# Three in-place masks, counts loaded by the chunk and biases as spare matmul partitions in a four-layer graph network

**Trace summary.** One profiled execution on the slowest core, in us unless ns is written; L12 is line 12 of the kernel. 1 busy time (PEld: TensorE's weight loads), 2 busy tenths in 40 slices (PEclk: granted clock), 3 DMA queues, 4 the chain that ended last, 5 costly groups with the idle time before them and its releaser, 6 DMA issues.

```text
span 1944.5 us, 30783 instructions
## 1 busy us (share of the span) xinstructions
PE 1816.2 (93%) x9905; PEld 1670.2 (86%) x9905; DVE 1255.6 (65%) x2272; ACT 774.9 (40%) x1487; POOL 319.4 (16%) x307
## 2 busy tenths in 40 slices
PE   6999989999999999999799999999999999999995
PEld 5887578988897898888799999699979999999994
DVE  6786659576857867695788457359815687343354
ACT  1334245444544554463345323234412454333221
POOL 1010024103310421240011102103300012000012
PEclk8999899999999999999899999999999999999997
DMA  3554211541172136112232223221102223021032
GB/s 82 155 141 119 75 42 39 116 120 31 58 137 70 39 79 148 41 49 106 96 103 88 79 68 124 68 83 55 32 13 98 60 88 114 6 72 40 7 100 95
DMA packets 105476, 152.54 MB, mean 78 GB/s; under 512 B 46373, under 2 KB 69065, under 8 KB 104587
## 3 DMA queue, kind: packets, MB, share of 16 engines
q1 hardware_dynamic: 96875, 119.61, 20.6%
q0 software_dynamic: 8480, 31.49, 7.5%
HBM read 113.34 MB, written 37.74 MB: 78 GB/s over the span
## 4 chain that ended last, share of the span: by engine, by line
PE 52%; DVE 16%; DMA 9%; issue 8%; ACT 3%; DVEq 1%; SPq 0%; ACTq 0%; POOL 0%; PEldq 0%
PE ps L2246 13%; PE ps L2307 10%; PE ps L2215 8%; PE ps L2384 8%; PE ps L2111 7%; DMA c_in<-counts_dram 6%; DVE tb L1780 4%; DMA mask_in<-masks_dram 3%; DVE tb L1773 3%; PE ps L2093 2%; DVE p_lo L1786 2%; PE ps L2173 1%; DVE junk L1686 1%; ACT p_hi L1223 1%; DVE ev L1909 1%
## 5 line engine op out<-in xcount | busy, mean ns | idle before, releaser
L2307 PE MATMUL ps<-p_hi,h_hi 125*128 125x418 f32 x840 | 281.0, 363 | 29.3 <-DVE p_lo L1786 12.0
L2307 PE MATMUL ps<-p_hi,h_lo 125*128 125x418 f32 x840 | 273.5, 354 | 0.0
L2307 PE MATMUL ps<-p_lo,h_hi 125*128 125x418 f32 x660 | 233.5, 354 | 0.0
L2384 PE MATMUL ps<-h_hi,p_hi 125*125 125x384 f32 (+1 forms) x800 | 194.3, 344 | 22.2 <-ACT p_hi L1156 9.2
L2246 PE MATMUL ps<-w_hi,ys_hi 128*125 128x384 f32 x600 | 205.2, 342 | 4.6 <-PE ps L2384 1.8
L1217 ACT ACTIVATE tb<-tb,s 125x418 f32<-125x418 f32 (+1 forms) x224 | 129.4, 586 | 191.4 <-DVE tb L1773 191.2
L2246 PE MATMUL ps<-w_lo,ys_hi 128*125 128x384 f32 x600 | 204.6, 341 | 0.0
L2246 PE MATMUL ps<-w_hi,ys_lo 128*125 128x384 f32 x600 | 204.1, 340 | 0.0
L865 POOL TENSOR_TENSOR acc<-acc,tb 125x418 f32<-125x418 f32 x135 | 166.5, 1233 | 200.5 <-DVE tb L1780 191.7
L2307 PEld LDWEIGHTS ps<-p_hi,h_hi 125*128 125x128 f32 x840 | 159.0, 189 | 45.4 <-DVE p_lo L1786 16.7
L2384 PE MATMUL ps<-h_lo,p_hi 125*125 125x384 f32 (+1 forms) x800 | 192.0, 341 | 0.0
(11 more groups left out here) (199 smaller groups left out, 3384.7 us busy)
## 6 DMA issues: line engine op xcount, KB each, us to landing
c_in<-counts_dram SPq DMA_DIRECT2D x180, 102.1 KB
mask_in<-masks_dram SPq DMA_DIRECT2D x60, 305.2 KB
ws<-in_L_gnn_W_dram SPq DMA_DIRECT2D x46, 384.0 KB, 3.5
c_in<-counts_dram SPq DMA_DIRECT2D x200, 61.0 KB
heads_dram<-add POOLq DMA_DIRECT2D x30, 375.0 KB, 5.7
y_dram<-ev POOLq DMA_DIRECT2D x30, 375.0 KB, 4.5
ev<-y_dram SPq DMA_DIRECT2D x30, 375.0 KB
ev<-in_x_dram SPq DMA_DIRECT2D x20, 375.0 KB
```

The source lines that it names most:

```text
L2307: last = pe.matmul(ps[:, first_bank(fb, c) + f, 0:TW], h_view((h_hi, h_lo)[a], width)[:, s, f * 128:(f + 1) * 128], (p_hi, p_lo)[b][:, s % ...
L2384: last = pe.matmul(ps[:P, bank + 2 * r + j, 0:w], (p_hi, p_lo)[a][:, s % RING, r * P:(r + 1) * P], h_view((h_hi, h_lo)[b], D)[:, s, j * HA ...
```

**Old kernel.**

| | before |
|---|---|
| time, median of 3 (lowest to highest) | 1938.31 us (1936.06 to 1941.87) |
| profiled execution, its own time / its span | 1946.49 us / 1944.5 us |
| PE busy | 1816.2 us (93%) |
| DVE busy | 1255.6 us (65%) |
| ACT busy | 774.9 us (40%) |
| POOL busy | 319.4 us (16%) |
| share of the chain that ended last: PE, DVE, DMA | 52%, 16%, 9% |
| of it `c_in<-counts_dram` and `mask_in<-masks_dram` | 6%, 3% |
| first product of L0's first head, 206 to 276 us: PE busy | 59.98 of 70 us, granted clock 0.85 |
| PE's wait at L2215 for DVE's queue (L1501) | 3.1 us in 2 places |

**Task.**

```python
edge_index = jnp.stack([src, dst])
x = _layernorm(x + _L0_gnn_ref(x, edge_index, ...))   # two GATs: 4 heads of 512, elu, then 1 head of 768
x = _layernorm(x + _L1_gnn_ref(x, edge_index, ...))   # one GCN
x = _layernorm(x + _L2_gnn_ref(x, edge_index, ...))   # two GATs of 768, relu between
x = _layernorm(x + _L3_gnn_ref(x, ..., edge_index))   # two GCNs of 768, relu between
...
# GAT: h = x @ W; e = leaky_relu(as[src] + ad[dst]); softmax of e over the edges of each dst
#      out[dst] = sum alpha * h[src]; + bias
# GCN: h = x @ W; out[dst] = sum dinv[src] * dinv[dst] * h[src]; + bias   (self loops included)
```

**Change tried.**

- A third mask buffer; the masked maximum writes its product over the mask instead of into a scratch tile, and the first head's maxima and first tiles come one product earlier.
- TensorE waits for W1's low part by thirds of the contraction instead of for all of it.
- The ring `p_hi`/`p_lo` no longer lies over W1, so the first tile of a head is split without waiting for the head's last product.
- In a GCN's `along`, one transfer loads the counts of a whole chunk (two buffers).
- The statistics of a finished chunk are put behind three tiles instead of one.
- The bias of layers 1 and 3 goes into the aggregation as two further contraction partitions (high and low) of the last tile against the square root of the degree; layer 0's bias is what the running sum of the heads is filled with. GpSimd's addition of the bias stays in layer 2 only.

```diff
+MASKS = 3
...
-                hold(sp, maxed, 2 * n["mp"] + 2 * i + r + 1)
-                sp.dma_start(mask_in[r][:], masks_dram[ds(2 * i + r, 1)].rearrange("t p n -> (t p) n")
-                             ).then_inc(mask_ld[r], 16)
+                hold(sp, maxed, 2 * n["mp"] + max(t, 2))
+                sp.dma_start(mask_in[t % MASKS][:], masks_dram[t]).then_inc(mask_ld[t % MASKS], 16)
...
-                nc.vector.tensor_tensor_reduce(out=junk[:], in0=x_row[:P, :], in1=mask_in[r][:] if loaded is None else loaded, scale=1.0, scalar=NONE,
+                nc.vector.tensor_tensor_reduce(out=loaded, in0=x_row[:P, :], in1=loaded, scale=1.0, scalar=NONE,
...
+                    for i in range(2):
+                        sp.dma_start(root_dram[i].rearrange("(t p) -> p t", p=P), root_parts[:, i, :].bitcast(F32),
+                                     allow_slow_non_contiguous=True).then_inc(root_stored, 16)
...
+                def chunk_of_counts(c):
+                    sp.wait_ge(p_low, n["tile"] + max(c - 1, 0) * T + RING)
+                    g = n["cc"] + c
+                    sp.dma_start(c_all[:, g % 2, :, :], C_T[:, :, c * BW:(c + 1) * BW]).then_inc(c_chunk[g % 2], 16)
+
+                def roots(c):
+                    sp.wait_ge(tile_used, n["tile"] + c * T + RING)
+                    sp.dma_start(p_tall[P:P + 2, (T - 1) % RING, 0, 0:BW].bitcast(F32), root_dram[:, c * BW:(c + 1) * BW]).then_inc(root_in, 16)
...
-                residual(0)
+                if layer == 2:
+                    residual(0)
...
+                act.wait_ge(b2_in, 32)
+                nc.scalar.activation(bias_hi2[:], bias_in2[:], ACT.Copy).then_inc(b2_high, 1)
                 graph_blocks_unrolled(block)
...
                 def last():
-                    act.wait_ge(gemm_done, n["q"] + T + 2)
-                    if not first:
-                        high(n, 0, TW)
+                    high(n, 0, TW)
                     finish(T - 1, 1)
...
                     if c and s == chunk_ends(kind) + 1:
-                        statistics(c - 1, 4 * ((c - 1) % 2))
+                        joined(c - 1, 4 * ((c - 1) % 2))
+                    if c and s == chunk_ends(kind) + 2:
+                        statistics(c - 1, 0)
                     if c and s == chunk_ends(kind) + 3:
+                        statistics(c - 1, 1)
+                    if c and s == chunk_ends(kind) + 4:
                         normalised(c - 1)
...
-                hold(pe, w1_low, W1_PIECES * (hd + 1))
...
+                        if t == 0 and k % (KD // W1_PIECES) == 0:
+                            hold(pe, w1_low, W1_PIECES * hd + k // (KD // W1_PIECES) + 1)
...
-                                    for j, w in enumerate((HALF, HALF + 2)):
+                                    for j, w in enumerate((HALF, HALF + 2) if kind == "gat" else (HALF, HALF)):
+                                        if kind == "gcn" and s == T - 1 and a == 0:
+                                            tile, h = p_tall[0:P + 2, s % RING, 0, :], h_tall[b][0:P + 2, s * HW:(s + 1) * HW]
```

More of the change, by code:

```diff
@@ L74 @@
 SOURCE_BANKS, X_BANKS, Y_BANKS = (0, 1, 2), (0, 1, 2), (3, 5, 7)
-MAX_FIRST = {0: 2, 1: 2, 2: 1, 3: 2, 4: 1, 5: 2}
+MAX_FIRST = {0: 2, 1: 2, 2: 2, 3: 1, 4: 2, 5: 1}
+MASKS = 3
+MASK_LOADS = [len(range(j, T, MASKS)) for j in range(MASKS)]
 def late(kind):
@@ L130, in build @@
         h_at = place[0]
-        h_hi = at("h_hi", [P, T * HW], F32R)
+        h_hi_tall = at("h_hi", [128, T * HW], F32R)
         h_lo_at = place[0]
-        h_lo = at("h_lo", [P, T * HW], F32R)
-        w_at = place[0]
+        h_lo_tall = at("h_lo", [128, T * HW], F32R)
+        h_tall, h_hi, h_lo = (h_hi_tall, h_lo_tall), h_hi_tall[0:P], h_lo_tall[0:P]
+        p_at = place[0]
+        p_tall = at("p_tall", [128, RING, 2, TW], F32R)
+        p_hi, p_lo = p_tall[0:P, :, 0, :], p_tall[0:P, :, 1, :]
+        heads_at = p_at + (2 * TW * 4 + 31) // 32 * 32
         w_hi = at("w_hi", [128, KD * D], F32R)
         w_lo = at("w_lo", [128, KD * D], F32R)
-        p_hi = at("p_hi", [P, RING, TW], F32R)
-        p_lo = at("p_lo", [P, RING, TW], F32R)
+        w_end = place[0]
         x_row_at = place[0]
@@ L175, in build @@
         eps_col = at("eps_col", [P, 1], F32)
+        root_parts = at("root_parts", [P, 2, T], F32R)
         params = at("params", [1, 4], I32)
         assert place[0] <= nc.sbuf_usable_end, (place[0], nc.sbuf_usable_end)
-        w2 = [at(f"w2_{part}", [128, KH, HW], F32R, offset=w_at + i * KH * HW * 4) for i, part in enumerate(("hi", "lo"))]
-        w1 = [at(f"w1_{part}", [128, KD * HID], F32R, offset=w_at + 2 * KH * HW * 4 + i * KD * HID * 4)
+        w2 = [at(f"w2_{part}", [128, KH, HW], F32R, offset=heads_at + (T * N * 2 + 31) // 32 * 32 + i * KH * HW * 4) for i, part in enumerate(("hi", "lo"))]
+        w1 = [at(f"w1_{part}", [128, KD * HID], F32R, offset=heads_at + i * KD * HID * 4)
               for i, part in enumerate(("hi", "lo"))]
[L183 to L189, removed]
+        assert 2 * KD * HID * 4 <= T * N * 2 and heads_at + (T * N * 2 + 31) // 32 * 32 + 2 * KH * HW * 4 <= w_end
+        masks_all = at("masks_all", [P, T, N], BF16, offset=heads_at)
+        w1_rows = at("w1_rows", [128, KD, HEADS * HID], F32, offset=heads_at)
+        assert heads_at + KD * HEADS * HID * 4 <= w_end
         w1_turned = at("w1_turned", [128, 2, 8, 128], F32, offset=tb_at)
@@ L215, in build @@
         dots_out = at("dots_out", [128, D // 2], F32, offset=bias_at)
-        junk = at("junk", [P, N], BF16, offset=tb_at)
-        mask_in = [at(f"mask_in{i}", [P, N], BF16, offset=tb_at + 2528 * (i + 1)) for i in range(2)]
+        mask_in = [at(f"mask_in{i}", [P, N], BF16, offset=tb_at + 2528 * i) for i in range(MASKS)]
+        assert 2528 * MASKS <= RING * TW * 4
         first_w1 = at("first_w1", [128, KD * HID], F32, offset=ys_at)
@@ L285, in build @@
         masks_in = [sem(f"masks_in{i}") for i in range(len(MASK_PARTS))]
-        mask_ld = [sem(f"mask_ld{i}") for i in range(2)]
+        mask_ld = [sem(f"mask_ld{i}") for i in range(MASKS)]
         maxed, step, xy_ready, amax_ready = sem("maxed"), sem("step"), sem("xy_ready"), sem("amax_ready")
+        c_chunk = [sem(f"c_chunk{i}") for i in range(2)]
         c_ld = [sem(f"c_ld{i}") for i in range(RING)]
@@ L298, in build @@
         agg2_mm, agg2_read, res_in, res_ready = sem("agg2_mm"), sem("agg2_read"), [sem(f"res_in{i}") for i in range(2)], sem("res_ready")
+        fill_in, b2_in, b2_high, b2_low, b2_stored = (sem(x) for x in ("fill_in", "b2_in", "b2_high", "b2_low", "b2_stored"))
+        root_high, root_low, root_stored, root_in = (sem(x) for x in ("root_high", "root_low", "root_stored", "root_in"))
         bias_in, var_ready, std_ready, ln_step = sem("bias_in"), sem("var_ready"), sem("std_ready"), sem("ln_step")
@@ L324, in after_heads @@
             n = {k: START[k] + HEAD[k] * HEADS for k in START}
-            return dict(n, q=n["q"] - T, rows=n["rows"] - 3, mp=n["mp"] - T // 2, ml=n["ml"] - T // 2, step=n["step"] - 6, xy=n["xy"] - 1)
+            return dict(n, q=n["q"] - T, rows=n["rows"] - 3, mp=n["mp"] - T // 2, ml=n["ml"] - 1, step=n["step"] - 6, xy=n["xy"] - 1)
         def input_begun(eng, n):
@@ L458, in pieces_at, with loads_at, count_tile @@
             return {step: k for k, step in enumerate(steps)}
-        def loads_at(steps, following):
+        def loads_at(steps, following, first=LOAD_AT, later=LOAD_LATER):
             if following is None or following[0] == "L0_W2":
                 return {}
-            return {LOAD_AT: (0, 1), **{steps[k - 2] + LOAD_LATER: (k,) for k in range(2, KD)}}
+            return {first: (0, 1), **{steps[k - 2] + later: (k,) for k in range(2, KD)}}
+        def count_tile(n, c, s, width):
+            return c_all[:, (n["cc"] + c) % 2, s, :] if width == BW else c_in[:, s % RING, 0:width]
         def to_make(then, t):
@@ L546, in head @@
                     do.product_sum(before, n, hd)
-                    n = dict(n, q=n["q"] + T, rows=n["rows"] + 1, mp=n["mp"] + T // 2, ml=n["ml"] + T // 2, xy=n["xy"] + 1,
+                    n = dict(n, q=n["q"] + T, rows=n["rows"] + 1, mp=n["mp"] + T // 2, ml=n["ml"] + 1, xy=n["xy"] + 1,
                              step=n["step"] + 6, sp=n["sp"] + T // 2)
@@ L585, in after_scores @@
         def after_scores(n):
-            return dict(n, q=n["q"] + T, sc=n["sc"] + 1, rows=n["rows"] + 3, mp=n["mp"] + T // 2, ml=n["ml"] + T // 2, xy=n["xy"] + 1,
+            return dict(n, q=n["q"] + T, sc=n["sc"] + 1, rows=n["rows"] + 3, mp=n["mp"] + T // 2, ml=n["ml"] + 1, xy=n["xy"] + 1,
                         step=n["step"] + 5)
@@ L594, in after_along @@
         def after_along(n, kind, following, eps):
-            n = dict(n, chunks=n["chunks"] + NC2, tile=n["tile"] + T * NC2, c2=n["c2"] + NC2, y=n["y"] + T, wp=n["wp"] + KD // 2,
```

(105 more changed lines are left out.)

54 lines of the change are left out of this document (35 added, 19 removed).

**After the run.** The kernel now needs 1.4% less time.

The changed kernel takes 1912.3 us (median of 4, 1908.44 to 1914.39) against 1938.57 us for the kernel before (median of 4). The ratio is 0.9861, 95% interval 0.9839 to 0.9883, which is 27 us. The profiled execution took 1908.44 us with a span of 1906.7 us. The profiled execution of before, at 1946.49 us, was a long one for its kernel, so the two traces differ by 37.8 us, 11 more than the medians; stretches compared between them are read with that in mind.

The account below looks back on a forecast made before the run. The prediction took TensorE, busy for 93% of the span, as the bound, with only its standstills to gain. Its terms, 11 + 8 + 6 + 4 + 3 + 2 - 3 = 31 us, gave 1907 us from 1938.3, range 1892 to 1924.

Parts of the forecast that it names:

- The premise that all the gain is time in which TensorE stands still: Whole kernel: TensorE is busy for 93% of the span, nearly no matmuls go, so only its standstills can be gained.
- Counts by the chunk: GCN `along`, layers 1 and 3: loading a chunk ahead, shorter statistics blocks and no GpSimd addition give back about 11 of 14 us.
- GpSimd's addition counted among the reasons of that term: GCN `along`, layers 1 and 3: having no GpSimd addition in between was to help give back the 11 us.
- First tiles of a head: Heads: of the 11.1 us wait for the first tile's `p_lo`, 8 us were expected back.
- Masks: Scores: three buffers take 6 of 7.4 us off the wait for the exponents' column; first head's product may give 3 more.
- W1 by thirds: Heads: W1's low part costs 2.4 us in one head, the queue behind it 3.1 in two others; thirds save 4.
- Layer 0's `along`: Layer 0's `along` stage: the change may give 2 us.
- A cost of 3 us at the start: Start: ScalarE waits for a bias queued behind W1's rows, and a scattered roots store precedes the first head's counts; 3 us allowed.
- The rival of the forecast: Store and early wait each delay first stages some 20 us, GCN chunks stay VectorE-bound: 1950 us; slower overall given 0.04.

**Why the prediction came out as it did.**

The change was forecast to take the kernel from 1938.3 to 1907 us and took it to 1912.3, inside the range of 1892 to 1924. **The main cause of the gain is that TensorE no longer waits at three places: the counts of the two GCN aggregations, loaded by the chunk; the masked maxima, fed by a third buffer; and W1's low part, awaited by thirds.** With those three put back together the kernel takes 1944.59 us beside 1944.67 for the kernel before (ratio 0.9999, interval 0.9984 to 1.0014); the matmuls are the same 9905 either way. The three are not the whole change: with them put back the kernel keeps some 6 us from the other parts (4.3 at the first head's first tile, 2.0 in layer 0's `along`) and pays 6.5 us more for the first head's product, whose new order of work needs the third buffer.

- *The premise that all the gain is time in which TensorE stands still.* It missed a part. Between the traces of before and after, TensorE's idle time fell by 26.7 us and its busy time by 11.1 us for the same matmuls, as the mean granted clock rose from 0.976 to 0.983. With the three parts put back it is 17.4 us busier than in the changed kernel, at 0.974. So in these profiled executions a part of the gain is matmuls run at 2.4 instead of 1.2 GHz, for which the sum had no term.
- *Counts by the chunk, 11 us forecast.* The mechanism was right: with tiles put back the kernel loses 7.4 us (ratio 0.9899 against 0.9861), and the chain again shows VectorE's join, then count transfers of 8 to 9 us. The term was too large: layer 3's stage gave 6 us of an excess of 9, layer 1's only 2 of about 5, and 3 us stayed in each. In layer 3 these are pauses of 0.4 to 0.8 us in front of each of the later four chunks, and chunks of 14.4 us behind a first one of 14.1; what holds them was not run. (The row cited for the transposed pairs, at 1065.68 us, lies in layer 0's `along`; the chain after has four such pairs of 1.28 us in layer 1's stage, so their price holds.)
- *GpSimd's addition counted among the reasons of that term.* Wrong: with the addition put back in layers 1 and 3 the ratio is 0.9860 against 0.9861. VectorE's busy time in layer 3's stage rises from 41.7 to 49.0 us, and each chunk's matmuls still take 14.35 us, since tiles lie ready ahead. The shorter blocks of statistics, the other reason, were not run by themselves.
- *First tiles of a head, 8 us forecast out of a wait of 11.1.* This is the step that failed. The wait did fall, to 4.6 us. 4.3 of it came in the first head, from 5.7 to 1.4 us; there the ring is not the cause, since with ScalarE's wait for the head's last product put back it is still 1.4. What is left is the first head's earlier order of work, which was not run by itself. In heads 1 to 3, clearing the ring of tiles from W1 moved a wait and removed none: in head 1 the idle time ahead of the first and second tile went from 1.27 and 1.73 to 0.55 and 3.00 us, and the aggregations of the three heads together took 249.9 us before, 251.0 in the changed kernel and 250.2 with the wait put back. With it put back the kernel is no slower (ratio 0.9833, interval 0.9812 to 0.9854). The sum read one wait of a chain as time to be had, while VectorE's pace for the second tile stood right behind it.
- *Masks, 6 us in the score products (the products by W beside which VectorE takes the masked maxima) and 3 in the first head.* Right in kind: TensorE's wait for the exponents' column, which follows the last maximum, fell from 7.4 to 1.2 us, and the stretch from a score product to its aggregation from 75.7 to 71.4 us in one and from 75.5 to 69.6 in the other. The first head's product fell from 54.2 to 49.9 us, 2.0 of this by TensorE's busy time, at a granted clock of 0.95 against 0.91. With two buffers inside the new order the kernel loses 13 us, of which some 6 are the first head's new order, which needs the third buffer; so the 9 us can be neither confirmed to the microsecond nor refuted.
- *W1 by thirds, 4 us.* Somewhat undersized: the two traces show 6.1 us less between each head's sum product (the product with W2) and the next head's product, over three heads. Undone alone it brings back waits of 5.0 us, and the kernel loses 7.4 us with an uncertainty of about 6.
- *Layer 0's `along`, 2 us.* The stage went from 119.6 to 117.6 us, the same in the run with three parts undone, so what gave it is the bias in the fill or the blocks of statistics; they were not run apart.
- *A cost of 3 us at the start, for the early wait of ScalarE and the scattered store of the roots.* None shows: the first head's product starts at 206.9 to 210.8 us in the runs with the change and at 211.6 before. It was not run by itself.

That the total came out near is in part luck: overstated gains (first tiles, counts) stood beside understated ones (W1, and the clock, which had no term) and a cost that did not show. The rival of the forecast, GCN chunks held by VectorE and a late start at 1950 us, is ruled out by the pace of the chunks and by the start of the first head's product.

**What to carry to other kernels.**

A wait in front of the first tile of a pipeline is worth only what the second tile's wait leaves of it: look one step further before it is put in the sum. A transfer issued tile by tile behind a consumer takes over that consumer's stalls, and a queue that also holds a later load passes them on; here one transfer per chunk, issued a chunk ahead, was worth 7 us. Idle time of TensorE is not the whole price of a wait: look at the granted clock behind it too. An order of work that is tuned to a new buffer should be undone with it when the buffer is priced alone.

**What the runs showed of the hardware.**

A GpSimd addition can hold up a VectorE instruction that reads two tiles of SBUF until it ends. In layer 0's `along` before, the same count instruction of VectorE with an addition beside it and without one, then the two additions of GpSimd:

```profile
993.31 3.52 DVE L1780 SCALAR_TENSOR_TENSOR tb<-tb,c_in 125x250 f32<-125x250 f32 x1 [0.70 <-DMA c_in<-counts_dram]
...
999.20 0.42 DVE L1780 SCALAR_TENSOR_TENSOR tb<-tb,c_in 125x250 f32<-125x250 f32 x1 [0.68 <-ACT tb L1217]
```

```profile
992.93 3.62 POOL L880 TENSOR_TENSOR ev<-ev,bias_row 125x768 f32<-125x768 f32 x2
```

The long one ended 0.3 us after the two additions did. The Trainium skill, page "SBUF — State Buffer", section "SBUF: two separate sides", says that VectorE and GpSimd hold a shared pair of ports exclusively for a whole instruction, and names a VectorE operation with two SBUF inputs beside a GpSimd one that reads SBUF; the trace agrees, with 3.52 us for 0.42. What the prediction had not reckoned with is how little it cost in the GCN stages: with the addition put back VectorE was busy 7 us longer in layer 3's stage with the same 91 instructions, and the time did not move.
